# A fused eight-layer network on 8 cores: intermediates rewritten in PSUM, small operations with one tensor input, a power in place of an exponential, loads on two queues, and a new instruction order

## The chip, the cores and the metric

The kernel runs on all 8 cores of one Trainium2 chip, each core on its own 2 of 16 sequences; no core waits for another. The metric is the device time of the slowest core in microseconds (us), lower is better. A profile shows one execution. Engines are named as the profile names them: PE is TensorE (PEld its weight loads), ACT is ScalarE, DVE is VectorE, POOL is GpSimd, SP the engine that only issues DMAs here.

## What is computed

The input is (16, 256, 128) float32. Six residual layers follow each other, each on the layer-normalised rows:

```python
x = x + 0.5 * moe16(layernorm(x))      # "F0": 16 experts of width 88, top 2, softmax gates
x = x + mamba2(layernorm(x))           # "M": the mixer
x = x + 0.5 * moe16(layernorm(x))      # same weights as the first
x = x + 0.5 * moe8(layernorm(x))       # "F1": 8 experts of width 256 and a shared one, top 2, sigmoid gates
x = x + attention(layernorm(x))        # "A": 16 heads of 8, rope, alibi, causal
x = x + 0.5 * moe8(layernorm(x))
```

Every expert is `silu(x @ Wg) * (x @ Wu) @ Wd`, and all experts are computed for all tokens. The mixer forms `dt = softplus(u @ W)`, `A_t = dt * -exp(A_log)`, a 4-tap convolution over 384 channels with PReLU, decays `exp(segsum(A_t))` that mask a product of the states B and C, and multiplies with `gelu(u @ W_in2)` before a second layer norm and a projection.

## The kernel before

**Tiling.** A core holds its 512 rows as four tiles of 128 tokens (`x[:, t]`), two per sequence `q`. Weights and activations are split in a high and a low float16 part, and a product is three passes (hi hi, hi lo, lo hi). The high part is made by ACT, the low one by POOL or DVE.

**Expert steps.** The two expert layers of each kind are cut into 60 steps (`STEPS`): 6 per sequence and F0 layer (two tiles of 128 hidden units each, the last one half), 9 per sequence and F1 layer (one expert each). A step is: `A` and `U`, the gate and up products (L1324); `act` on ACT, Silu or Tanh (L793); with Tanh a further DVE operation `v` (L1042); in F0 `m` and the spread gates `G` (L1053, L1359) and `h` (L1072), in F1 only `h` (L1053); `hhi` on ACT (L802), `hlo` on POOL (L652), 128x512 each; `down` on PE (L1377); and the sum into `x`, `fsum` in F0 (L1080, once a layer and sequence), `gate` in F1 (L1094 for the shared expert, L1101 for the others). `BY_TANH` names seven Tanh steps, those that lie among exponentials.

**Rows and routing.** Each of 12 layer starts is `stats` (DVE, L953, L959, L962), `rstd` (POOL power, L619), `shift` (DVE, L976: `-mean * rstd`), `xn` (ACT, L770), `T` (PE transposes), `xhi`, `xlo`. The router's products go through DVE (`top`, `index`, `weights`, L993 to L1032) with a power on POOL between (L626). In F0, POOL then weights and sums the gate and cuts it into three bfloat16 parts in seven dependent operations (L640 to L645).

**PSUM.** The mixer's products go round three half banks (`ring`), in the order `MIX_ORDER`; a use may start when the use three before it in that order has been released. In this kernel the first reader of a product copies it to SBUF and releases the half bank, and the rest works on the copy: `bcc` (L815, ACT) before `bcv` (L1125, L1128), `xc` (L1133) before `xv` (L1137, L1138), `decay` (L828, ACT) before `mt` (L1151). The attention uses two 1024-column pairs in the order `PAIR_ORDER`; `project` is released by the second rope product (L1212), and the sum (L1220), the high part (L856) and the low part (L1223) work in SBUF.

**Softplus.** `dts` (L1111 to L1115) on DVE, Exp (L808) and Ln (L810) on ACT, `dts2` (L1118, L1120) on DVE, then the triangles `trid` on POOL (L662). The rate `exp(A_log)` is an Exp on ACT (L747). The functions of ACT need tables, and a change of function brings an ACT_TABLE_LOAD in front of the activation.

**Loads.** SP issues in this order: `x` of sequence 0, `ident`, `wr0`, `w1g` chunk 1, `x` of sequence 1, `w1u` 1, `w2` 0, the router's four small tensors, `w2` 1, 13 mixer loads (`convw`, 2304 KB, and `win1` among them, the broadcast `xbias` last), nine attention loads, and, once DVE has made the six low parts of the F0 weights, the F1 weights. ACT issues `w1g` 0, `w1u` 0 and `sel`. The first tap product (L1399, `tap`) waits for all 13 mixer loads.

**Order.** The order of each engine is written by hand as due times: the table `AT` (L337 to L470) holds for every step of every kind a time in us, `interleave` merges an engine's tracks by it, and the engine issues in that order. A due time does not start anything: each step still waits for its semaphores, and everything behind it on its engine waits with it. The last entries for `h`, `hhi` and `hlo` are 251.12, 251.9 and 252.62, the last of `stats` and `xlo` 226.07 and 231.29, and the last of `gate` 255.32.

## Time and profile before

| | us |
|---|---|
| median of 3 runs | 275.38 (275.04 to 276.66) |
| the profiled execution | 277.55 |
| its span on the slowest core, 2 | 275.8 |
| spans of all cores | 266.6 to 275.8 |
| busy in the span: PE, DVE, ACT, POOL | 225.0, 185.1, 156.7, 134.0 |

A span runs from a core's first instruction to its last; the 1.75 us between 275.8 and 277.55 lie around it. Busy is the time in which at least one instruction of the engine runs. Matmuls are pipelined, so one of 0.38 us can be followed by the next after 0.1 us. All rows are of core 2 where no other is named.

### The profile page before, as it was taken

The page shows a single profiled execution, that of the slowest core. Times are in us where ns is not written, and L with a number is a line of the kernel's source. Part 1 is how long each engine was busy: PE and PEld are TensorE (multiplying, and loading weights), DVE is VectorE, ACT ScalarE, POOL GpSimd, SP SyncE. Part 2 cuts the span into 40 slices and gives each one's busy share as a digit, 9 for nine tenths or more (in the row PEclk, how much of TensorE's full clock was granted, in tenths as well). Part 3 has the DMA queues.
Part 4 walks back from the last instruction along what each step waited for, and adds up shares of the span by engine and source line. Part 5 has one row for each costly group of instructions (what it writes and reads, how often), then busy time and mean ns, then how long its engine had stood idle before and what let it go on. Part 6 is the DMA issues. An engine that isn't in the chain of part 4 may idle for free. (4 is left out here: it accounts for less than half of the span.)

```text
span 275.8 us, 6321 instructions; the slowest of 8 cores (266.6 to 275.8 us)
## 1 busy us (share of the span) xinstructions
PE 225.0 (82%) x2398; PEld 173.2 (63%) x2398; DVE 185.1 (67%) x492; ACT 156.7 (57%) x265; POOL 134.0 (49%) x152
## 2 busy tenths in 40 slices
PE   0468698899387979869999799888968866999893
PEld 0236376678165758748799597665734445898782
DVE  2477555778746785768777787872584797568663
ACT  3346488998328744454665454768334485465450
POOL 3134348856833245547666444175211383356553
PEclk9999799999959898999999999996695995699999
DMA  6889791000000002200000000000000000000000
GB/s 149 252 224 281 202 388 48 0 2 0 1 2 0 0 0 73 83 2 4 0 2 0 4 2 0 2 0 2 2 0 4 0 5 2 0 2 2 20 2 19
DMA packets 7022, 12.29 MB, mean 45 GB/s; under 512 B 2256, under 2 KB 5072, under 8 KB 6480
## 3 DMA queue, kind: packets, MB, share of 16 engines
q1 hardware_dynamic: 6560, 11.00, 12.8%
q10 hardware_dynamic: 432, 0.88, 1.5%
q8 instruction: 19, 0.31, 0.5%
q14 instruction: 11, 0.09, 0.1%
HBM read 11.62 MB, written 0.26 MB: 43 GB/s over the span
## 5 line engine op out<-in xcount | busy, mean ns | idle before, releaser
L652 POOL TENSOR_TENSOR work_mem<-work_mem 128x512 f16<-128x512 f32 (+1 forms) x60 | 67.9, 1133 | 66.0 <-ACT work_mem L802 65.9
L802 ACT ACTIVATE work_mem<-work_mem 128x512 f16<-128x512 f32 (+1 forms) x60 | 36.7, 612 | 33.8 <-DVE work_mem L1053 19.2
L793 ACT ACTIVATE work_mem<-set 128x512 f32<-128x512 f32 (+1 forms) x60 | 34.6, 577 | 24.5 <-PE set L1324 19.8
L1053 DVE TENSOR_TENSOR work_mem<-work_mem,set 128x512 f32<-128x512 f32 (+1 forms) x53 | 35.5, 670 | 18.1 <-PE set L1324 16.5
L1377 PE MATMUL bO<-w2F1hi,work_mem 128*128 128x128 f16 x288 | 28.3, 222 | 2.5 <-DVE x L1101 2.4
L706 POOL TENSOR_TENSOR seq_mem<-work_mem,seq_mem 128x1024 f16<-128x1024 f32 x8 | 17.2, 2146 | 18.1 <-ACT seq_mem L884 18.1
L1101 DVE SCALAR_TENSOR_TENSOR x<-bO,rgate,x 128x128 f32<-128x128 f32 x64 | 19.4, 344 | 6.5 <-PE bO L1377 6.4
L1377 PEld LDWEIGHTS bO<-w2F1hi,work_mem 128*128 128x128 f16 x288 | 20.0, 99 | 4.3 <-DVE x L1101 3.3
L619 POOL TENSOR_TENSOR rstd<-vpe,neghalf 128x2 f32<-128x2 f32 x12 | 8.9, 738 | 28.1 <-DVE vpe L962 28.0
L1072 DVE TENSOR_TENSOR work_mem<-work_mem,set 128x512 f32<-128x512 f32 (+1 forms) x24 | 15.4, 641 | 6.4 <-PE set L1359 5.7
L1377 PE MATMUL bO<-w2F0hi,work_mem 128*128 128x128 f16 x176 | 16.9, 219 | 1.9 <-POOL work_mem L652 1.4
L1233 DVE TENSOR_REDUCE stage_mem<-set 128x8 f32<-128x1024 f32 x12 | 14.5, 1220 | 5.3 <-PE set L1491 5.2
L1324 PE MATMUL set<-xhi,w1gF1hi 128*128 128x256 f16 x72 | 14.7, 288 | 3.7 <-DVE work_mem L1042 3.7
L882 ACT ACTIVATE work_mem<-set 128x1024 f32<-128x1024 f32 x12 | 12.3, 1027 | 8.2 <-PE set L1491 8.2
L770 ACT ACTIVATE xn<-x,shift,rstd 128x128 f32<-128x128 f32 x24 | 10.5, 484 | 10.4 <-DVE shift L976 10.3
L1324 PE MATMUL set<-xhi,w1uF1hi 128*128 128x256 f16 x72 | 14.6, 287 | 1.8 <-DVE work_mem L1053 1.8
L1324 PE MATMUL set<-xhi,w1gF1lo 128*128 128x256 f16 x72 | 14.7, 288 | 0.0
L1324 PE MATMUL set<-xlo,w1uF1hi 128*128 128x256 f16 x72 | 14.5, 285 | 0.0
L1324 PE MATMUL set<-xlo,w1gF1hi 128*128 128x256 f16 x72 | 14.5, 285 | 0.0
L1324 PE MATMUL set<-xhi,w1uF1lo 128*128 128x256 f16 x72 | 14.5, 285 | 0.0
L1377 PEld LDWEIGHTS bO<-w2F0hi,work_mem 128*128 128x128 f16 x176 | 12.2, 98 | 3.4 <-POOL work_mem L652 1.7
L1377 PE MATMUL bO<-w2F1lo,work_mem 128*128 128x128 f16 x144 | 14.2, 222 | 0.0
(258 smaller groups left out, 580.3 us busy)
## 6 DMA issues: line engine op xcount, KB each, us to landing
conv_mem<-convw_dram SPq DMA_DIRECT2D x1, 2304.0 KB, 11.9
stage_mem<-w1g_dram SPq DMA_DIRECT2D x1, 1152.0 KB, 11.2
stage_mem<-w1u_dram SPq DMA_DIRECT2D x1, 1152.0 KB, 13.5
stage_mem<-w_dram SPq DMA_DIRECT2D x1, 1152.0 KB, 15.8
conv_mem<-spreadm_dram SPq DMA_DIRECT2D x1, 512.0 KB, 3.6
stage_mem<-w1g_dram SPq DMA_DIRECT2D x1, 448.0 KB, 8.9
stage_mem<-w1u_dram SPq DMA_DIRECT2D x1, 448.0 KB, 9.7
stage_mem<-w_dram SPq DMA_DIRECT2D x1, 448.0 KB, 5.1
```

Of the source, the lines that this page charges most:

```text
L652: pool.tensor_tensor(ehh[1][:, g % HHDEEP, 0:w], eh[:, g % HDEEP, 0:w], ehh[0][:, g % HHDEEP, 0:w], ALU.subtract)\
L706: pool.tensor_tensor(plo[:, n % PRING, :], pt[:, n % PTRING, :], phi[:, n % PRING, :], ALU.subtract).then_inc(S["plo_pool"], 1)
L770: ins = act.activation(xn[:, t, :], x[:, t, :], ACT.Identity, scale=rstd[:, t:t + 1], bias=shift[:, t:t + 1])
L793: act.activation(eact[:, g % 2, 0:st.width], gate_bank[:, 0:st.width], func, scale=scale).then_inc(S["e_act_ready"], 1)
L802: act.activation(ehh[0][:, g % HHDEEP, 0:w], eh[:, g % HDEEP, 0:w], ACT.Copy).then_inc(S["e_hhi_ready"], 1)
L882: act.activation(pt[:, n % PTRING, :], src, ACT.Exp, scale=AD ** -0.5)
L1053: return dve.tensor_tensor(dst, act_of(g), up, ALU.mult)
L1072: dve.tensor_tensor(dst, act_of(g), spread_gates[:, 0:st.width], ALU.mult).then_inc(S["e_h_ready"], 1)
L1101: ins = dve.scalar_tensor_tensor(row, down_half[:, t * P:(t + 1) * P], rgate[:, st.stage, t, e:e + 1], row, ALU.mult, ALU.add)
L1233: dve.tensor_reduce(dst, pair_of(q, name)[:, :].rearrange("p (h k) -> p h k", k=P), AX, ALU.max, negate=True)\
L1324: ins = nc.tensor.matmul(dst[:, half * SEQ:(half + 1) * SEQ], W[name, st.kind][p][:, t * P:(t + 1) * P], xs[r][:, tok], start=n == 0 and h ...
L1377: ins = nc.tensor.matmul(down_half[:, t * P:(t + 1) * P], ehh[p][:, g % HHDEEP, half * SEQ + t * P:half * SEQ + (t + 1) * P], W["w2", st.k ...
```

## The change

- SP loads both halves of `x` first, then `convw` and `win1` ahead of the other mixer loads, on a semaphore of their own for which alone the first tap waits; `wr1` and `rb` come after the mixer loads; ACT's queue takes `experts`, `identb` and `w2` chunk 1.
- The exponential of softplus and the rate are powers of e on POOL (`step_powers`, `mixer_rate`).
- `bc`, `xc`, `seg0`, `seg1` and `project` are rewritten in their banks and released by their last reader; `dt` too, until `dd` is made. `spread1`, which takes the pair of `project`, now starts after `qklo`.
- The shift is one `tensor_scalar` per tile with a pointer scalar. The gates are four `tensor_scalar` (compare with the index, multiply with the weight, both pointer scalars) and one reduction on DVE; POOL only cuts the parts, in four operations.
- `yoff` comes before `yd`, `first4` before `second0`. `BY_TANH` is a list of seven steps, and `high_probabilities` is new but runs over an empty list.
- Nearly all due times change. The last entries are now: `h`, `hhi`, `hlo` 233.94, 234.67, 235.35; `stats`, `xlo` 211.41, 216.02; `gate` 237.64. The nine late high pieces (`latehi`) are due 38.0 to 62.36, where three of nine were due before 37; `tap` 0 is due 24.71 (24.63 before).

```diff
-        ROUTER = [("experts", experts), ("identb", identb), ("wr1", wr["F1"]), ("rb", rb)]
-        MIXER_LOADS = [("wdt", wdt), ("win2", win2), ("w3", w3), ("lng", lng), ("lnb", lnb), ("slope", slope), ("alog", alog), ("win1", win1),
-                       ("convw", convw), ("tri", tri), ("later", later), ("bcbias", bcbias), ("xbias", xbias)]
+        ROUTER, LATE_ROUTER = [("experts", experts), ("identb", identb)], [("wr1", wr["F1"]), ("rb", rb)]
+        MIXER_LOADS = [("wdt", wdt), ("win2", win2), ("w3", w3), ("lng", lng), ("lnb", lnb), ("slope", slope), ("alog", alog),
+                       ("tri", tri), ("later", later), ("bcbias", bcbias), ("xbias", xbias)]
...
-        MIX_ORDER = ["dt", "bc", "xc", "cum", "g", "seg0", "seg1", "u2", "yd", "yoff", "hnT", "my"]
-        PAIR_ORDER = ["project", "spread0", "spread1", "first0", "first1", "first2", "max0", "first3", "second0", "first4", "first5",
+        MIX_ORDER = ["dt", "bc", "xc", "cum", "g", "seg0", "seg1", "u2", "yoff", "yd", "hnT", "my"]
+        PAIR_ORDER = ["project", "spread0", "spread1", "first0", "first1", "first2", "max0", "first3", "first4", "second0", "first5",
...
+        def dt_part(q, n):
+            c = 2 * ST * HEADS * n
+            return ring_of(("dt", q))[:, c:c + ST * HEADS].rearrange("p (t h) -> p t h", t=ST)
...
-            "fsum": [37.68, 65.25, 105.3, 124.09],
...
-            "madd": [72.31, 96.32],
...
-            "rope": [151.01, 184.32],
...
-            "slo": [155.79, 188.78],
...
-            "add": [191.99, 225.63],
...
+            "fsum": [36.66, 61.29, 98.51, 113.68],
...
+            "mpow": [44.21, 68.21],
...
+            "madd": [67.33, 88.15],
...
+            "rope": [140.96, 172.84],
...
+            "slo": [146.87, 178.58],
...
+            "add": [180.82, 210.45],
...
-            sp.dma_start(x[:, 0:ST, :], x_dram[:, 0]).then_inc(x_loaded[0], 16)
+            for q in range(NSEQ):
+                sp.dma_start(x[:, q * ST:(q + 1) * ST, :], x_dram[:, q]).then_inc(x_loaded[q], 16)
             load(sp, "ident", ident, ident_loaded)
             load(sp, "wr0", wr["F0"], wr0_loaded)
             load_first(sp, "w1g", 1)
-            sp.dma_start(x[:, ST:2 * ST, :], x_dram[:, 1]).then_inc(x_loaded[1], 16)
             load_first(sp, "w1u", 1)
             load_first(sp, "w2", 0)
-            for n, dst in ROUTER:
-                load(sp, n, dst, router_loaded)
-            load_first(sp, "w2", 1)
+            load(sp, "convw", convw, conv_loaded)
+            load(sp, "win1", win1, conv_loaded)
             for n, dst in MIXER_LOADS:
                 load(sp, n, dst, mixer_loaded)
+            for n, dst in LATE_ROUTER:
+                load(sp, n, dst, late_router_loaded)
...
-                    for k in range(2):
-                        chain(pool.tensor_tensor(eq[:, k, :, :], eq[:, k, :, :], fgw[:, q, :, k:k + 1].broadcast_to([P, ST, E0]), ALU.mult))
-                    chain(pool.tensor_tensor(gate[:, :, :], eq[:, 0, :, :], eq[:, 1, :, :], ALU.add))
-                    chain(pool.tensor_copy(part[0], gate[:, :, :]))
-                    chain(pool.tensor_tensor(gres[:, :, :], gate[:, :, :], part[0], ALU.subtract))
+                    chain(pool.tensor_copy(part[0], gate[:, q]))
...
+                pool.tensor_tensor(rate[:, :], euler[:, :, :].rearrange("p t k -> p (t k)"), alog[:, :], ALU.pow).then_inc(S["rate_ready"], 1)
...
+                pool.tensor_tensor(de[:, t, :], euler[:, 0:1, 0:1].broadcast_to([P, ST, HEADS]), dtc[:, t, :], ALU.pow).then_inc(S["e_ready"], 1)
...
+            for n, dst in ROUTER:
+                load(act, n, dst, router_loaded)
+            load_first(act, "w2", 1)
...
-                act.activation(de[:, t, :], dtc[:, t, :], ACT.Exp).then_inc(S["e_ready"], 1)
                 act.wait_ge(S["e_ready"], q + 1)
-                act.activation(sp_[:, t, :], de[:, t, :], ACT.Ln, bias=1.0).then_inc(S["sp_ready"], 1)
+                act.activation(dt_part(q, 1), de[:, t, :], ACT.Ln, bias=1.0).then_inc(S["sp_ready"], 1)
...
-                act.activation(bcc[q][:, :], ring_of(("bc", q))[:, 0:SEQ], ACT.Identity, scale=1.0 / CS, bias=bcbias[:, 0:1])\
-                   .then_inc(ring_sem(("bc", q)), 1)
+                bank = ring_of(("bc", q))[:, 0:SEQ]
+                act.activation(bank, bank, ACT.Identity, scale=1.0 / CS, bias=bcbias[:, 0:1]).then_inc(S["bc_biased"], 1)
...
-                    dve.scalar_tensor_tensor(shift[:, t], mv[:, t, 0], -1.0, rstd[:, t], ALU.mult, ALU.mult).then_inc(S["r_shift_ready"], 1)
+                    for t in seq_tiles(q):
+                        ins = dve.tensor_scalar(shift[:, t:t + 1], mv[:, t, 0:1], rstd[:, t:t + 1], -1.0, ALU.mult, ALU.mult)
...
-                    for n in range(2):
-                        ch.add(dve.tensor_tensor(eq[:, n, :, :], experts[:, 0:ST, 0:e], rtopf[:, :, n:n + 1].broadcast_to([P, ST, e]), ALU.is_equal))
...
+                        ch.link(dve.tensor_scalar(rgw[:, :, 1], rpout[:, :, 0], 1.0, None, ALU.add))
+                        ch.link(dve.reciprocal(rgw[:, :, 0], rgw[:, :, 1]))
+                        for t in range(ST):
+                            ch.add(dve.tensor_scalar(rgw[:, t, 1:2], rpout[:, t, 0:1], rgw[:, t, 0:1], None, ALU.mult))
...
+                    for t in range(ST):
+                        for n in range(2):
+                            ch.add(dve.tensor_scalar(req[:, t, 0:e, n], experts[:, 0, 0:e], rtopf[:, t, n:n + 1], rgw[:, t, n:n + 1],
+                                                     ALU.is_equal, ALU.mult))
                     ch.join()
-                    dve.tensor_tensor(rgate[:, s, :, :], req[:, 0, :, :], req[:, 1, :, :], ALU.add).then_inc(S["e_weights"], 1)
+                    dst = gate[:, q] if kind == "F0" else rgate[:, s, :, :]
+                    dve.tensor_reduce(dst, req[:, :, 0:e, :], AX, ALU.add).then_inc(S["e_weights"], 1)
...
-                dve.scalar_tensor_tensor(xc[:, :, :], ring_of(("xc", q))[:, :].rearrange("p (t c) -> p t c", t=ST), 1.0 / CS,
-                                         xbias[:, :].unsqueeze(1).broadcast_to([P, ST, INNER]), ALU.mult, ALU.add).then_inc(ring_sem(("xc", q)), 1)
+                xc = ring_of(("xc", q))[:, :].rearrange("p (t c) -> p t c", t=ST)
+                dve.scalar_tensor_tensor(xc, xc, 1.0 / CS, xbias[:, :].unsqueeze(1).broadcast_to([P, ST, INNER]), ALU.mult, ALU.add)\
+                   .then_inc(S["xc_biased"], 1)
                 yield AT["xv"][q]
-                ring_wait(dve, ("xc", q), 1)
-                ch.link(dve.tensor_scalar(xneg[:, :, :], xc[:, :, :], 0.0, slope[:, 0:1], ALU.min, ALU.mult))
-                dve.scalar_tensor_tensor(xv[q][:, :, :], xc[:, :, :], 0.0, xneg[:, :, :], ALU.max, ALU.add).then_inc(S["xs_val"], 1)
+                dve.wait_ge(S["xc_biased"], q + 1)
+                ch.link(dve.tensor_scalar(xneg[:, :, :], xc, 0.0, slope[:, 0:1], ALU.min, ALU.mult))
+                dve.scalar_tensor_tensor(xv[q][:, :, :], xc, 0.0, xneg[:, :, :], ALU.max, ALU.add).then_inc(ring_sem(("xc", q)), 1)
...
-                    ring_wait(dve, (f"seg{t}", q), 1)
-                    d = decay[q][:, t, :].rearrange("p (h l) -> p h l", l=P)
-                    dve.tensor_tensor(d, d, gm[:, q * ST + t, :].unsqueeze(1).broadcast_to([P, HEADS, P]), ALU.mult).then_inc(S["mt_ready"], 1)
+                    dve.wait_ge(S["decay_ready"], ST * q + t + 1)
+                    use = (f"seg{t}", q)
+                    dve.tensor_tensor(mt[q][:, t, :].rearrange("p (h l) -> p h l", l=P), ring_of(use)[:, :].rearrange("p (h l) -> p h l", l=P),
+                                      gm[:, q * ST + t, :].unsqueeze(1).broadcast_to([P, HEADS, P]), ALU.mult).then_inc(ring_sem(use), 1)
...
-                dve.tensor_tensor(qk[:, :, :], rope[:, :, 0, :], rope[:, :, 1, :], ALU.add).then_inc(S["qk_summed"], 1)
+                dve.wait_ge(S["roped"], 2 * (q + 1))
+                dve.tensor_tensor(src[:, :, 0, :], src[:, :, 0, :], rope[:, :, :], ALU.add).then_inc(S["qk_summed"], 1)
                 yield AT["qklo"][q]
                 dve.wait_ge(S["part_hi"], q + 1)
-                dve.tensor_tensor(qks[q][:, :, 1, :], qk[:, :, :], qks[q][:, :, 0, :], ALU.subtract).then_inc(S["part_lo"], 1)
...
-                            pe.wait_ge(mixer_loaded, ALL_MIXER)
+                            pe.wait_ge(conv_loaded, 32)
...
-                        pe.wait_ge(S["xs_val"], q + 1)
-                        pe.wait_ge(S["mt_ready"], ST * (q + 1))
+                        for other in ("xc", "seg0", "seg1"):
+                            ring_wait(pe, (other, q), 1)
...
-                pe.wait_ge(S["part_lo"], q + 1)
+                pair_wait(pe, q, "project", 1)
```

## Rows read from the trace of the kernel before

**Rows 1.** The page, busy time by engine: busy us (share of the span) xinstructions.
```profile
PE 225.0 (82%) x2398; PEld 173.2 (63%) x2398; DVE 185.1 (67%) x492; ACT 156.7 (57%) x265; POOL 134.0 (49%) x152
```

**Rows 2.** Single lines of DVE (min/median/max ns, first and last start), and the chain.
```profile
L1080 DVE SCALAR_TENSOR_TENSOR x<-bO,x x4: 417/422/426, 44.6 to 133.9; 128x256 f32<-128x256 f32 x4
...
L1182 DVE TENSOR_TENSOR x<-x,set x2: 422/422/422, 80.8 to 107.0; 128x256 f32<-128x256 f32 x2
...
L1255 DVE TENSOR_TENSOR x<-x,bT x2: 420/421/422, 202.6 to 243.4; 128x256 f32<-128x256 f32 x2
...
272.90 0.35 DVE x L1101
```

**Rows 3.** Busy by stretch, core 2: length, busy PE PEld DVE ACT POOL, clock, DMA, GB/s.
```profile
0.00:44.60 44.60, 28.35 (x195) 18.80 (x196) 22.50 (x73) 25.04 (x46) 17.27 (x40) 0.96 0.79 238
44.60:80.80 36.20, 27.84 (x244) 21.97 (x242) 26.69 (x57) 26.29 (x46) 25.41 (x22) 0.92 0.01 1
80.80:107.00 26.20, 22.60 (x154) 16.82 (x150) 18.40 (x55) 15.52 (x25) 9.70 (x16) 0.85 0.00 1
107.00:133.90 26.90, 23.70 (x280) 19.69 (x277) 20.02 (x67) 13.09 (x27) 15.68 (x23) 1.00 0.13 41
133.90:202.60 68.70, 63.12 (x797) 49.74 (x794) 49.07 (x122) 40.04 (x64) 33.06 (x28) 0.93 0.01 2
202.60:243.40 40.80, 32.61 (x425) 22.98 (x424) 28.03 (x59) 21.84 (x31) 16.11 (x11) 0.79 0.01 2
243.40:275.80 32.40, 26.77 (x319) 23.18 (x317) 20.38 (x65) 14.92 (x28) 16.74 (x15) 1.00 0.03 10
```

**Rows 4.** Timelines (start, us, line, [idle before]): DVE and PE core 2, PE core 3.
```profile
11.56 0.49 DVE L953 BATCH_NORM_STATS2 stats<-x 128x6 f32<-128x128 f32 x2 [3.56 <-DMA x<-x_dram]
...
30.13 3.75 PE L1399 MATMUL set<-conv_mem,win 128*128 128x384 f32 x6 [2.45 <-DMA xbias<-xbias_dram]
...
28.04 2.10 PE L1399 MATMUL set<-conv_mem,win 128*128 128x384 f32 x6
```

**Rows 5.** Groups by line and shape, ScalarE: xcount | busy us, mean ns | idle before.
```profile
L793 ACT ACT_TABLE_LOAD x4 | 5.1, 1283 | 0.1
...
L808 ACT ACT_TABLE_LOAD x2 | 2.6, 1283 | 0.0
L810 ACT ACT_TABLE_LOAD x2 | 2.6, 1283 | 0.0
...
L747 ACT ACT_TABLE_LOAD x1 | 1.3, 1283 | 0.0
```

**Rows 6.** Groups by line and shape, POOL: the router's power.
```profile
L626 POOL TENSOR_TENSOR rpout<-euler,rpin 128x4 f32<-128x4 f32 x4 | 4.0, 1005 | 0.3
```

**Rows 7.** DVE: single lines, a group with its mean, timeline; then PE's timeline.
```profile
L976 DVE SCALAR_TENSOR_TENSOR shift<-mv,rstd x12: 147/154/1453, 6.8 to 246.0; 128x2 f32<-128x2 f32 x12
...
L1030 DVE TENSOR_TENSOR req<-req,rgw x8: 161/172/1791, 129.9 to 257.5; 128x16 f32<-128x16 f32 x8
...
L1030 DVE TENSOR_TENSOR req<-req,rgw 128x16 f32<-128x16 f32 x8 | 4.5, 597 | 0.4
...
L1053 DVE TENSOR_TENSOR work_mem<-work_mem,set x53: 414/686/690, 17.2 to 269.2; 128x512 f32<-128x512 f32 x50, 128x256 f32<-128x256 f32 x3
...
224.79 1.76 DVE L1027 TENSOR_SCALAR rgw<-rpout 128x4 f32<-128x4 f32 x1
...
229.71 0.61 PE L1324 MATMUL set<-xhi,w1gF1hi 128*128 128x256 f16 x2 [3.50 <-DVE work_mem L1042]
```

**Rows 8.** Timeline of DVE, second mixer.
```profile
86.65 0.68 DVE L1133 SCALAR_TENSOR_TENSOR work_mem<-set,xbias 128x512 f32<-128x512 f32 x1
...
88.22 1.35 DVE L1138 SCALAR_TENSOR_TENSOR seq_mem<-work_mem,seq_mem 128x512 f32<-128x512 f32 x1
```

**Rows 9.** Busy time of one line by stretch: L732, then L612.
```profile
0.00:44.60 44.60, 2.51 (x3) 0.96 0.79 238
...
0.00:44.60 44.60, 2.26 (x2) 0.96 0.79 238
```

More of the change, by code:

```diff
@@ L232, in build @@
         mpad = conv_mem.take([P, ST, 4, P], F16)
-        rope = stage_mem.take([P, 2, 2, SEQ])
+        rope = stage_mem.take([P, 2, SEQ])
         qks = [stage_mem.take([P, 2, 2, SEQ], F16) for _ in range(NSEQ)]
@@ L482, in build @@
         DVE_PHI = []
[L484 to L485 removed]
+        BY_TANH = [10, 11, 42, 43, 44, 45, 46]
         def f0_steps(g):
@@ L875, in probabilities @@
                         wait_plo(act, n - PTRING)
-                        if n >= PRING:
+                        if n >= PRING and n not in DVE_PHI:
                             act.wait_ge(S["pv_done"], n - PRING + 1)
```

318 lines of the change are left out of this document (160 added, 158 removed), and 62 rows, old and new, of the table AT.

## Prediction

> **What bounds the kernel now.** I read the page first, then where the layers end on the slowest core, then the busy time of each engine between those ends, then the waits and single operations. The page [rows 1] shows TensorE busy in 82% of the span, but that is no bound: its busy time counts matmuls in flight, and in the seven stretches between layer ends [rows 3] it is busy in 64% to 92% of the time, with DVE, ScalarE and POOL below it. What costs is how the five in-order instruction streams wait for each other. That order is written out: the table `AT` holds a due time for every step, each engine issues by it, and its times can be laid beside the trace. The metric is the slowest core, core 2, so I read its rows.
>
> **The due times against the trace.** Layer ends are marked by one DVE sum each [rows 2]. Between these marks, in us:
>
> stretch: due before / traced / due after
> start to `fsum` 0: 37.7 / 44.6 / 36.7
> to `madd` 0: 34.6 / 36.2 / 30.7
> to `madd` 1: 24.0 / 26.2 / 20.8
> to `fsum` 3: 27.8 / 26.9 / 25.5
> to `add` 0: 67.9 / 68.7 / 67.1
> to `add` 1: 33.6 / 40.8 / 29.6
> to the last `gate`: 29.7 / 29.5 / 27.2
>
> So the table said 255.3 and the chip took 272.9 to the same instruction, 17.6 more. The differences are +6.9, +1.6, +2.2, -0.9, +0.8, +7.2, -0.2: two stretches hold 14.1 of the 17.6. The table of the changed kernel says 237.6, 17.7 less. The question is how much of that the chip gives. It is a plan and not a measurement, so each part below is priced from rows, and the plan is used for the sum of all the reordering, which no single row can price.
>
> **Loads.** Today the first tap product waits for all 13 mixer loads, the last of them a broadcast; on core 2 TensorE sat idle 2.45 us for it, and the product then took 3.75 us, where core 3 did it without the wait in 2.10 us [rows 4]. The slowest core thus lost 2.45 + 1.65 = 4.1 us. After the change the tap waits only for `convw` and `win1`, which are issued ahead of the small loads, while `w2` chunk 1 and the router's tables move to ScalarE's queue. I take the 4.1 us as gained (bounds: 0, if `convw` itself is the late one, and 4.1). The second half of `x` is issued second instead of fifth on SP; today its statistics start at 11.56 us after 3.56 us of waiting [rows 4]. Late weights still wait for all six low parts, and SP's attention loads still stand ahead of them; the first use of the late weights is now due at 38.0, after `fsum` 0, so I cost that at nothing, up to 2 us if they land late.
>
> **Tables and powers.** Three Exp activations leave ScalarE: the rate, and one per sequence in softplus. Each function change costs a table load of 1.28 us [rows 5]: L808's two go, L747's one goes, and with it one of L793's four, which only brought Silu back. That is 4 x 1.28 = 5.1 us less on ScalarE. The Exp and the Ln of softplus each loaded a table [rows 5], so taking the Exp away saves its 1.28. The Trainium skill (ScalarE: Activation LUTs, Table sets: the hidden batching unit) says that ln followed by exp needs only one load, because one set holds both. The trace disagrees here: by the page the two softplus loads would have been one already, and the saving 2 x 1.28 = 2.6 less, which would put the forecast below at 257.8. In their place POOL does a power of 8 elements per partition; one of 4 takes 1.0 us [rows 6], so I bound it by 1.0 and 2.0 and take 1.6. It stands on the path from step sizes to the triangles. Against the Exp's table load of 1.28 alone it saves nothing in latency; the gain is ScalarE's free time. Queued behind it on POOL are the low products.
>
> **Small operations.** A small DVE operation takes 0.15 to 0.17 us, but one on SBUF that starts while POOL works on a large SBUF tile ends only when POOL does: the shift has median 154 and maximum 1453 ns, the gate product 172 and 1791, while the large product with one operand in PSUM has median 686 and maximum 690 [rows 7]. In the second attention layer L1027, 4 elements, took 1.76 us and the gate product behind it 1791 ns, 1.6 us too much each, and TensorE then stood idle 3.50 us [rows 7]. The change writes the shift and the gate products with one tensor input and pointer scalars. If they escape the hold: 1.3 for each held shift (two of twelve) and 8 x (597 - 172) ns = 3.4 us for the gates, 6.0 us of DVE time; else nothing. Of the two 1.6 us holds only the second goes, since L1027 stays as it is, so I credit 1.6 in that stretch and leave the shifts in today's excess. The Trainium skill (SBUF — State Buffer, Who interferes with whom) speaks against this part: `tensor_scalar` itself may take the port pair that DVE shares with POOL. By this page the new gate operations would be held as before and the forecast would be that of the pointer rival, 256.8; no row shows a pointer-scalar operation of this size starting under a large POOL tile. Counts grow a little: two shifts for one and four gate products for four, small against the rest.
>
> **Intermediates in PSUM.** Operations with an operand in PSUM are not held [rows 7], and take the same 0.69 us. But the bank comes free later: `xc` is now released by L1138's successor instead of L1133's, 2.24 us later in this trace [rows 8]. There are five such holds per sequence (`bc`, `xc`, `seg0`, `seg1`, `project`). What hides them is TensorE's other work due in between; the next user of each bank mostly needs the same result anyway (`yd` needs both `mt`). The lengthening for `project`, whose bank `spread1` needs, stands in the new due times (from `rope` to `slo` 4.8 before, 5.9 after). I take no more; bounds 0 and 10 x 2.24 = 22.4.
>
> **Gates on POOL, and the order.** The gate parts of each F0 stage lose three of seven POOL operations, and DVE sums the gate itself; what that gives stands in the new due times. The same holds for `yoff` ahead of `yd`, for `first4` ahead of `second0`, and for the seven Tanh steps, of which there are seven before and after: they cost the same DVE operations in other places. `high_probabilities` issues nothing, as `DVE_PHI` is empty.
>
> **A check on the second stretch.** It is due 30.7 us. ScalarE was busy 26.3 there [rows 3]; the three late high pieces of the first stretch (2.5 us [rows 9], and as much again for their scaled copies of the same size) move in, one table load of 1.3 goes: 30.0. POOL: 25.4, plus two late low pieces 2.3 [rows 9], the power 1.6, one bias sum 0.7: 30.0. Both would be 98% busy, which in-order engines that wait for each other won't reach. I give it 33.5.
>
> **The sum.** Due times after, with the excess of today where its cause stays:
> 36.7 + 2.8 (6.9 less 4.1) = 39.5; 33.5; 20.8 + 2.2 = 23.0; 25.5; 67.1 + 0.8 = 67.9; 29.6 + 5.6 (7.2 less 1.6; the granted clock of 0.79 [rows 3] stays) = 35.2; 27.2. Sum 251.8. Add 0.9, since part of the shortening is only that delays are entered smaller (first rival): 252.7. To the end of the span 2.9 (275.8 - 272.9), around it 1.75 (277.55 - 275.8): 257.35 against 277.55 for the profiled execution, 20.2 less. That execution lies 2.17 above the median of the runs shown, 275.38, so the forecast is 275.38 - 20.2 = **255.2 us**.
>
> **The rivals.**
> *Re-costing.* The plan is shorter mostly because it assumes shorter delays. In the last step `h` to `hhi` to `hlo` went from 0.78 + 0.72 to 0.73 + 0.68, in the last layer start `stats` to `xlo` from 5.22 to 4.61: 60 steps x 0.09 and 12 starts x 0.6 are 12.6 of 17.7 us. Then only loads and tables pay: 275.4 - 4.1 - 5.1 = 266.2. For: the engines were never full, and a tighter plan does not make an operation shorter. Against: `fsum` 3 to the end was traced at the due times within 1 us outside one stretch. 0.22.
> *Pointer scalars are held all the same*, as the page's rule has it: 1.6 comes back, 256.8. 0.15.
> *The excess was mostly blocking and late loads*, and goes: 237.6 + 2.8 + 2.8 + 2.9 + 1.75 - 2.17 = 245.7. 0.10.
> *Banks* (the other side). TensorE's queue stops at a held bank and the expert products behind it stop too; each exposed hold costs 2.24, and the product after it runs slow as the tap did, 1.65: 3.9 each. All ten: 294. It ends slower than before once more than 20.2 / 3.9 = 5 of 10 are exposed, in the two mixers. 0.05.
> *Half of it* (re-costing, and two exposed holds): 266.2 + 7.8 = 274.0, no change. 0.03.
> The forecast itself: 0.45.
>
> **Range and chances.** The likeliest case is 255.2. From 247 to 267 lie the forecast, the pointer rival and re-costing, with their fringes some 0.8; below it half of the fast case, above it the last two. Within 1% (2.75 us, about what a measurement of this kernel tells from no change) lies 0.04, beyond it slower 0.05, faster 0.91.
>
> **What would show it.** Marks near 39.5, 73, 96, 121.5, 189.4, 224.6 and 251.8. Ten table loads instead of 14. The first tap product before 28 us on every core. Gate and shift operations never above 0.3 us, or the pointer rival holds. ScalarE and POOL near 90% between the first two marks. If banks matter, TensorE waits at L1447's, L1458's and L1512's successors on DVE's `mt`, `xv` and `qklo`. It would be wrong if the late weights, now all behind `fsum` 0, push everything in the mixer, or if the clock stays low longer.

## The result, and the profile after

| | before | after |
|---|---|---|
| median of 21 runs each, us | 275.04 | 276.85 |
| ratio, 95% interval | | 1.0066 (1.0042 to 1.0090) |
| the profiled execution | 277.55 | 276.85 |
| its span on the slowest core | 275.8 (core 2) | 275.1 (core 0) |
| spans of all cores | 266.6 to 275.8 | 271.9 to 275.1 |
| median core: span, granted clock | 269.4, 0.943 | 273.7, 0.925 |

The changed kernel is 0.7% slower; 255.2 was forecast. In some executions the cores of one die run longer at a lower granted clock: the ratios leave these out, and so do the times of the kernel before in the experiments, while the other medians take all runs (without them e5 would be 0.7 us lower, e6 0.5, the others at most 0.3).

The slowest core hides what happened. In the profiled execution before, one core stood 5 us above the next; after, all eight lie within 3.2 us, and the median core needs 4.3 us more. So I compare the median core from here on: each mark is the end of the same DVE sum as in [rows 2], taken on every core, and the middle of the eight.

| stretch, us | before | after | due before, after | forecast (slowest core) |
|---|---|---|---|---|
| start to `fsum` 0 | 41.8 | 45.2 | 37.7, 36.7 | 39.5 |
| to `madd` 0 | 36.2 | 32.5 | 34.6, 30.7 | 33.5 |
| to `madd` 1 | 25.1 | 22.9 | 24.0, 20.8 | 23.0 |
| to `fsum` 3 | 26.9 | 28.5 | 27.8, 25.5 | 25.5 |
| to `add` 0 | 68.6 | 72.9 | 67.9, 67.1 | 67.9 |
| to `add` 1 | 38.7 | 39.7 | 33.6, 29.6 | 35.2 |
| to the last `gate` | 29.7 | 29.7 | 29.7, 27.2 | 27.2 |

The two mixer stretches gained 5.9 us, about as forecast. Everything else, forecast shorter, came out longer or unchanged: +3.4 at the start, +1.6 to `fsum` 3, +5.3 from there to `add` 1.

The page of the changed kernel, busy time and granted clock (which answers to [rows 1]):

```profile
PE 224.4 (82%) x2398; PEld 173.2 (63%) x2398; DVE 192.5 (70%) x520; ACT 151.2 (55%) x258; POOL 135.0 (49%) x143
...
PEclk9997999999687999889999999985795999599999
```

DVE worked 7.4 us more, though it was meant to work less. The marks and the two rewritten small operations on core 0 (minimum, median and maximum ns, first and last start; compare [rows 2, 7]):

```profile
L1095 DVE SCALAR_TENSOR_TENSOR x<-bO,x x4: 411/416/425, 44.7 to 130.3; 128x256 f32<-128x256 f32 x4
...
L1200 DVE TENSOR_TENSOR x<-x,set x2: 420/420/421, 77.2 to 100.9; 128x256 f32<-128x256 f32 x2
...
L1279 DVE TENSOR_TENSOR x<-x,bT x2: 410/413/416, 202.8 to 242.7; 128x256 f32<-128x256 f32 x2
...
L986 DVE TENSOR_SCALAR shift<-mv,rstd x24: 199/204/214, 8.9 to 245.9; 128x1 f32<-128x1 f32 x24
...
L1043 DVE TENSOR_SCALAR req<-experts,rtopf,rgw x32: 279/289/2166, 18.8 to 258.4; 128x16 f32<-128x16 f32 x16, 128x8 f32<-128x8 f32 x16
...
270.65 0.62 DVE x L1116 x2
```

The stretches on core 0 (columns as in [rows 3]):

```profile
0.00:44.70 44.70, 27.23 (x197) 19.29 (x198) 27.54 (x83) 18.41 (x39) 14.57 (x33) 0.96 0.80 224
44.70:77.20 32.50, 27.59 (x242) 21.87 (x241) 21.77 (x57) 28.27 (x47) 28.53 (x24) 0.90 0.05 20
77.20:100.90 23.70, 20.72 (x155) 15.16 (x152) 17.60 (x59) 13.44 (x22) 10.00 (x14) 0.92 0.01 1
100.90:130.30 29.40, 26.50 (x279) 20.97 (x277) 23.11 (x74) 14.12 (x28) 15.78 (x20) 0.94 0.11 37
130.30:202.80 72.50, 63.58 (x792) 49.94 (x792) 49.60 (x124) 40.06 (x64) 32.58 (x27) 0.91 0.01 2
202.80:242.70 39.90, 33.09 (x431) 23.43 (x432) 31.09 (x62) 22.65 (x32) 17.93 (x12) 0.83 0.01 2
242.70:275.10 32.40, 25.71 (x315) 22.55 (x311) 21.83 (x67) 14.27 (x26) 15.60 (x14) 1.00 0.03 9
```

ScalarE and POOL reached 28.3 and 28.5 us in the second stretch of 32.5, where the forecast's check had said 30.0 of 33.5. The groups of ScalarE, POOL and DVE that answer to [rows 5 to 7]:

```profile
L804 ACT ACT_TABLE_LOAD x3 | 3.8, 1283 | 0.1
...
L819 ACT ACT_TABLE_LOAD x2 | 2.6, 1283 | 0.0
...
L690 POOL TENSOR_TENSOR de<-euler,dtc 128x8 f32<-128x8 f32 x2 | 3.3, 1644 | 1.1 <-DVE dtc L1127 1.0
...
L1043 DVE TENSOR_SCALAR req<-experts,rtopf,rgw 128x8 f32<-128x8 f32 x16 | 8.9, 625 | 0.4
...
L1043 DVE TENSOR_SCALAR req<-experts,rtopf,rgw 128x16 f32<-128x16 f32 x16 | 4.5, 346 | 0.4
```

Ten table loads, as forecast, and a power of 8 elements at 1.64 us, as bounded. But the new gate operations (L1043, which compare and multiply in one) take 8.9 + 4.5 = 13.4 us in 32 instructions. Before, DVE took 4.5 us for the products of F1 (L1030, 8 instructions) and 1.2 + 1.0 for the comparisons (L1018, 16 instructions); the products of F0 were POOL's. The shift never passes 214 ns here; the gates go up to 2166.

### The profile page after: what moved, and what is told of

Its sections match the earlier page's. It is cut to its first block, busy times and chain, and to the rows that moved or that the text cites. A ratio compares the mean times of both kernels' runs of the same rounds, so it can differ in the third digit from the quotient of the medians.

```text
span 275.1 us, 6331 instructions; the slowest of 8 cores (271.9 to 275.1 us)
## 1 busy us (share of the span) xinstructions
PE 224.4 (82%) x2398; PEld 173.2 (63%) x2398; DVE 192.5 (70%) x520; ACT 151.2 (55%) x258; POOL 135.0 (49%) x143
## 4 chain that ended last, share of the span: by engine, by line
PE 40%; DVE 29%; issue 9%; ACT 9%; DVEq 7%; DMA 3%; POOL 1%; SPq 0%; ACTq 0%; POOLq 0%
PE set L1348 16%; PE bO L1401 7%; DVEq L912 6%; DVE work_mem L1068 6%; DVE stage_mem L1248 3%; DMA wr<-wr_dram 3%; DVE req L1043 2%; DVE x L1116 2%; PE set L1294 2%; PE set L1536 2%; PE set L1511 2%; DVE work_mem L1087 1%; PE set L1423 1%; PE set L1471 1%; ACT work_mem L804 1%
## 5 line engine op out<-in xcount | busy, mean ns | idle before, releaser
L813 ACT ACTIVATE work_mem<-work_mem 128x512 f16<-128x512 f32 (+1 forms) x60 | 36.8, 615 | 44.1 <-DVE work_mem L1068 30.6
L804 ACT ACTIVATE work_mem<-set 128x512 f32<-128x512 f32 (+1 forms) x60 | 34.6, 576 | 26.2 <-PE set L1348 17.5
L1308 PE MATMUL bT<-ident,xn 128*128 128x128 f32 x20 | 5.1, 347 | 11.9 <-ACT xn L781 11.8
## 6 DMA issues: line engine op xcount, KB each, us to landing
stage_mem<-w1u_dram SPq DMA_DIRECT2D x1, 1152.0 KB, 13.4
```

The costliest lines, as they stand in the source:

```text
L804: act.activation(eact[:, g % 2, 0:st.width], gate_bank[:, 0:st.width], func, scale=scale).then_inc(S["e_act_ready"], 1)
L813: act.activation(ehh[0][:, g % HHDEEP, 0:w], eh[:, g % HDEEP, 0:w], ACT.Copy).then_inc(S["e_hhi_ready"], 1)
```

## The experiments

Times are medians of each kernel's 4 to 12 runs. The runs were made in batches, and the kernel before, run beside each, moved: 273.0 us beside e1 to e4, 272.8 beside e5 to e7 and h1, 276.2 beside e9 to e12, 274.5 beside e13 to e16, 275.1 beside e17 and e18, and 275.0 beside the changed kernel. A difference to the changed kernel's 276.85 compares two batches, so by these figures it is uncertain by 1 to 2 us. So ratios to the kernel before are given too (the changed kernel's is 1.007), and the marks of the traces. "Half-speed time" is 2 x (1 - granted clock) x span, median core: 30.8 us before, 41.1 after. Stretches come from each run's profiled execution, median core.

### The order and the operations, each alone

**e1_old_order**: the changed kernel with the old due times.

```diff
-            "fsum": [36.66, 61.29, 98.51, 113.68],
+            "fsum": [37.68, 65.25, 105.3, 124.09],
...
-        BY_TANH = [10, 11, 42, 43, 44, 45, 46]
+        BY_TANH = [9, 10, 11, 12, 42, 43, 44]
```

> The changed kernel with the due times and the order of the kernel before; all operations, loads and PSUM uses stay new (the power of the rate at 32.32, of softplus at 46.4 and 74.4, Ln at 47.7 and 75.5; yoff stays ahead of yd). Theory O, that the new order is what gives back the gain (later start, longer second half with a slower TensorE clock): 268 to 272, the stretch from fsum 3 to the last gate back near 137 us on the median core instead of 142. Theory P, that the new operations (gates with pointer scalars, banks held longer) cost it: 277 to 281, no better than the changed kernel.

281.4, ratio to the kernel before 1.031 (1.027 to 1.036).

**e2_new_order**: the kernel before with the new due times and orders.

```diff
-        MIX_ORDER = [..., "u2", "yd", "yoff", "hnT", "my"]
+        MIX_ORDER = [..., "u2", "yoff", "yd", "hnT", "my"]
```

> The kernel before with the due times and orders of the changed one (Exp and Ln of softplus together at the time of the power, 44.21 and 68.21; the same seven Tanh steps); its loads and operations stay old. Theory O: 278 to 283, since the order costs and the parts that save are missing. Theory P: 268 to 273.

290.2, ratio 1.064 (1.054 to 1.074).

Both theories fall, since each half alone is worse than either kernel. With the new operations the new order is worth 4.6 us; with the old ones it costs 17.3. The new operations cost 8.5 us in the old order and save 13.4 in the new one. Of e2's loss 8.1 us lie between `fsum` 0 and `madd` 0 (44.3 against 36.2 before, and 32.5 after): there TensorE on core 3 waited once for 5.0 us for the step sizes that Exp and Ln bring. So the fair question is what each part costs within each order.

### The loads

**e3_old_loads** (on the changed kernel) and **e4_new_loads** (on the one before):

```diff
-            for q in range(NSEQ):
-                sp.dma_start(x[:, q * ST:(q + 1) * ST, :], x_dram[:, q]).then_inc(x_loaded[q], 16)
+            sp.dma_start(x[:, 0:ST, :], x_dram[:, 0]).then_inc(x_loaded[0], 16)
             load(sp, "ident", ident, ident_loaded)
             load(sp, "wr0", wr["F0"], wr0_loaded)
             load_first(sp, "w1g", 1)
+            sp.dma_start(x[:, ST:2 * ST, :], x_dram[:, 1]).then_inc(x_loaded[1], 16)
```

> The changed kernel with the load order of the kernel before (all on SP but w1g 0, w1u 0 and sel; x of sequence 1 after w1g 1; the first tap still waits for convw and win1 alone). If the loads make the first stretch 3.4 us longer (ident, wr0 and w1u 0 landing later behind the second half of x): fsum 0 near 42 and 273 to 274. If the order does: fsum 0 stays near 45 and the time within 1 us of 276.9.

> The kernel before with nothing changed but the loads (order, queues, and the first tap waiting for convw and win1 alone). Forecast's step: the slowest core gains 4.1 us, 271.3. If the new load order costs at the start: 276 to 278, with the first gate product (L1324) about 1.5 us later.

e3: 280.4; `fsum` 0 at 48.2 instead of 45.2. e4: 273.7, ratio 1.001 (0.997 to 1.005). The new loads are worth 3.5 us in the new order (3.0 of them at `fsum` 0), which is written for them, and nothing measurable in the old one. The 4.1 us that the forecast credited were those of one core in one execution: in the profiled execution before, TensorE idled ahead of the first tap for 2.45 us on core 2, 1.29 and 0.54 us on two others and not at all on five; in e4 no core idles there, and another core (core 3, 273.3 us) is the slowest.

### The bank of `project`

**e5_oo_noproj** (on e1) and **e7_noproj** (on the changed kernel): project is copied out and released by the second rope product again.

```diff
-                    dst = src[:, :, 0, :] if k == 0 else rope[:, :, :]
-                dve.tensor_tensor(src[:, :, 0, :], src[:, :, 0, :], rope[:, :, :], ALU.add).then_inc(S["qk_summed"], 1)
-                dve.tensor_tensor(qks[q][:, :, 1, :], src[:, :, 0, :], qks[q][:, :, 0, :], ALU.subtract).then_inc(pair_sem(q, "project"), 1)
+                dve.tensor_tensor(qk[:, :, :], rope[:, :, 0, :], rope[:, :, 1, :], ALU.add).then_inc(S["qk_summed"], 1)
+                dve.tensor_tensor(qks[q][:, :, 1, :], qk[:, :, :], qks[q][:, :, 0, :], ALU.subtract).then_inc(S["part_lo"], 1)
```

> e1_old_order (all new operations in the old order, 281.4) with project alone copied out to SBUF again and released by the second rope product. Bank theory: the product spread1 behind it no longer waits for qklo (2.88 us of idle TensorE in one place of e1, 1.17 in another) and the clock stays up; fsum 3 to add 0 falls from 74.3 by 4 to 6 us, time 276 to 278. Rival, the small operations cost it: no change, 281.

> The changed kernel (new order) with project alone copied out to SBUF again. If the new order has made room for the longer hold (spread1 due after qklo): 276 to 277.5, no change. If the hold still costs in the new order: 273 to 275, gained between fsum 3 and add 0.

e5: 279.2; the stretch to `add` 0 fell from 74.2 to 69.6. In e1 the product `spread1` had waited for `qklo` (timeline of TensorE, e1_old_order, core 3):

```profile
199.40 1.01 PE L1504 MATMUL set<-conv_mem,identh 128*128 128x256 f16 x4 [2.88 <-DVE stage_mem L1212]
```

In e7 nothing moved (276.9; 72.8 against 72.9): the new order does the other work first. The bank rival's mechanism is thus real, at 2.88 and 1.17 us in two places of e1, where the order is not made for it. Only `project` was tried; the four banks of the mixer were not.

### Small operations and powers

**e6_oo_nosmall** (on e1), **e12_nosmall** and **e11_nopow** (on the changed kernel). The first pair of lines is from e6 and e12, which also put the gates back; the second is e11's:

```diff
-                        ins = dve.tensor_scalar(shift[:, t:t + 1], mv[:, t, 0:1], rstd[:, t:t + 1], -1.0, ALU.mult, ALU.mult)
+                    dve.scalar_tensor_tensor(shift[:, t], mv[:, t, 0], -1.0, rstd[:, t], ALU.mult, ALU.mult)
...
-                pool.tensor_tensor(de[:, t, :], euler[:, 0:1, 0:1].broadcast_to([P, ST, HEADS]), dtc[:, t, :], ALU.pow)
+                act.activation(de[:, t, :], dtc[:, t, :], ACT.Exp)
```

> e1_old_order with the shift and the gates as before (one operation with two tensor inputs for the shift, comparison and product with broadcast inputs, POOL multiplies and sums the gates of F0). Bank theory: 280.5 to 281.5, small. Rival: 276 to 278, with the F0 stretches (fsum 0 to 1, 30.6, and fsum 2 to 3, 20.0) each about 1 us shorter.

> The changed kernel (new order) with the shift and the gates as before. The gate operations with pointer scalars are held by POOL as the ones before were (28 of 53 starts under POOL's large tiles took 1.1 us or more), so: no gain from them, 276 to 278. If the forecast's 6 us of DVE time had come: 279 or more.

> The changed kernel (new order) with the rate and the softplus exponential back on ScalarE (the rate at 32.32, Exp and Ln together at 46.88 and 69.28), 14 table loads instead of 10. If the powers are what lets the new order win in the mixer (fsum 0 to fsum 1 took 26.0 with them and 36.6 in e2 without): that stretch grows by 3 us or more, time 280 to 285. If the order alone does it: 277.5 to 279, the 5 us of ScalarE's time partly hidden.

e6: 280.6 against 281.4 for e1, too small a difference for these runs. e12: 279.4, 2.5 us above the changed kernel, but its ratio of 1.010 (1.005 to 1.015) overlaps the changed kernel's 1.007 (1.004 to 1.009). So the small operations may save up to 2.5 us in the new order, where I had expected nothing; that is not clear of noise. Its trace shows the shift in its old form held again (groups of e12, then of the changed kernel, core 0):

```profile
L991 DVE SCALAR_TENSOR_TENSOR shift<-mv,rstd 128x2 f32<-128x2 f32 x12 | 6.6, 550 | 2.6 <-POOL rstd L626 2.5
...
L986 DVE TENSOR_SCALAR shift<-mv,rstd 128x1 f32<-128x1 f32 x24 | 3.9, 205 | 2.1 <-POOL rstd L625 2.1
```

The held shifts of core 0 start at 47.95, 75.20 and 183.90, in the two stretches that are longer in e12 (to `madd` 0 35.3 us against 32.5, to `add` 0 74.8 against 72.9); that they are the reason is argued from the place. The new shift escapes the hold, the new gates do not. e11: 281.2 (four runs of 280.2 to 283.6), so the powers save about 4.4, with 1.8 and 2.6 us more in the two mixer stretches without them. From `fsum` 0 to `fsum` 1 it took 27.7 us against 26.1, less than the 3 us expected.

### A mixture of orders

**h1**: old due times up to `fsum` 0 and behind `fsum` 3, new ones between, `project` in SBUF.

```diff
-            "madd": [67.33, 88.15],
+            "madd": [68.35, 89.17],
...
-            "add": [180.82, 210.45],
+            "add": [182.6, 216.24],
```

> A mixture: the new operations but for project, which is in SBUF as before; due times of the kernel before up to fsum 0 and behind fsum 3, of the changed kernel between. If each stretch takes what it took where its order stood (median core 41.8, 83.9, 137.1): span 265 to 266 on the median core, 270 to 272 in time, faster than both. If the stretches do not add (orders and operations fit only together): 274 or more.

272.9, ratio 1.000 (0.996 to 1.003); span 267.3, between the two expectations. The start (41.2) came as expected, the middle took 85.0 instead of 83.9 and the second half 138.7 instead of 137.1 us. Kept there, the new order is the better one in the mixers; the old one is the better one at both ends.

### TensorE's clock

**e9_fill**: matmuls that compute nothing used, where TensorE waits.

```diff
+            def keep_busy(bank, n):
+                for _ in range(n):
+                    nc.tensor.matmul(bank[:, 0:P], ident[:, :], ident[:, :], start=True, stop=True)
...
+                        if s == 0:
+                            keep_busy(idle_bank, 12)
...
+                    if k == A_ROWS[1]:
+                        wait_gate_bank(pe, 42)
+                        keep_busy(gate_bank, 6)
```

> The changed kernel with 29 added matmuls (128x128 f32, ident by ident, into banks that nothing holds then) where TensorE waits and its clock falls soon after: 12 ahead of the first gatesT, 5 ahead of the second maximum's wait in the first attention, 6 ahead of the transpose of the second attention's rows, 6 ahead of the last pv of the first attention. Nothing else changes. Clock theory (half-speed time of 41 us a core against 31 before, and 13.6 us of it in the 24.0 us before add 0, is what the second half lost): half-speed time falls to 25 to 32, the stretch before add 0 to 21 or less, time 273 to 275. Rival, the chain of steps costs it and the clock only follows: half-speed time may fall, time stays within 1 us of 276.9 or rises.

273.1, ratio 0.987 (0.970 to 1.003): work was added and the kernel became 3.8 us faster. Its four runs took 272.5 to 275.4, where none of the changed kernel's is below 275.7. Stretches before `add` 0 and behind it on core 3, before, after and in e9 (columns as in [rows 3]), first the kernel before:

```profile
180.90:198.70 17.80, 15.11 (x233) 10.80 (x232) 9.42 (x21) 10.82 (x15) 6.35 (x5) 0.81 0.01 2
198.70:237.20 38.50, 30.43 (x425) 21.46 (x424) 28.05 (x59) 21.79 (x31) 15.97 (x11) 0.87 0.01 2
```

The changed kernel:

```profile
177.00:200.20 23.20, 17.43 (x254) 12.53 (x248) 10.41 (x24) 13.39 (x18) 9.12 (x6) 0.71 0.01 2
200.20:240.00 39.80, 33.08 (x431) 23.43 (x432) 31.04 (x62) 22.62 (x32) 17.93 (x12) 0.83 0.01 2
...
180.80:191.00 10.20, 8.50 (x94) 5.23 (x95) 1.95 (x4) 8.85 (x12) 7.00 (x5) 0.50 0.00 1
232.00:238.80 6.80, 6.80 (x82) 5.62 (x81) 3.29 (x7) 3.44 (x6) 3.94 (x3) 0.50 0.01 2
```

And e9:

```profile
177.00:199.00 22.00, 19.48 (x298) 15.59 (x295) 10.88 (x26) 13.47 (x19) 9.82 (x6) 0.92 0.01 3
199.00:237.00 38.00, 30.47 (x420) 21.68 (x419) 31.37 (x60) 22.32 (x33) 17.04 (x12) 0.87 0.01 2
```

After, the part from the second F1 stage to `add` 0 took 23.2 us at a granted clock of 0.71; with the added matmuls it took 22.0 at 0.92 (21 or less was expected), though its busy time is larger. The last two rows of the changed kernel are two stretches that ran at 1.2 GHz throughout. Ahead of the first, DVE's cast behind a maximum ran under a low probability of POOL, and TensorE stood idle twice (timelines of the changed kernel, core 3):

```profile
176.29 2.13 POOL L719 TENSOR_TENSOR seq_mem<-work_mem,seq_mem 128x1024 f16<-128x1024 f32 x1 [4.82 <-ACT seq_mem L894]
...
177.19 1.29 DVE L1212 CAST conv_mem<-stage_mem 128x16 f16<-128x16 f32 x1
...
179.13 0.40 PE L1551 MATMUL set<-identh,conv_mem 128*128 128x128 f16 x4 [1.15 <-DVE conv_mem L1215]
...
182.15 0.69 PE L1308 MATMUL set<-ident,xn 128*128 128x128 f32 x2 [1.51 <-ACT xn L781]
```

What followed was a chain that nothing covers (rows, `project`, rope, spread, first scores of the second sequence), whose matmuls ran at half speed. Half-speed time: 28.5 us in e9, 41.1 after.

### The start

**e10_start**:

```diff
-            "rhi": [7.54],
-            "rlo": [8.93],
-            "stats": [4.9, 6.51, 37.13,
+            "rhi": [8.8],
+            "rlo": [9.3],
+            "stats": [4.9, 8.0, 37.13,
```

> The changed kernel with four due times of the start moved: the router weights' high part behind the first normalised rows (7.54 to 8.8; it waits for wr0, 0.97 us on ScalarE), its low part to 9.3, the second statistics behind the first shift (6.51 to 8.0; 1.29 us of waiting for x on DVE), its power to 8.2. If these two waits in front of the first rows make the start late: first gate product 1.2 to 2 us earlier, fsum 0 at 43 to 44 instead of 45.2, time about 275.5. If something later bounds fsum 0 (gate parts, taps): fsum 0 within 0.5 of 45.2.

275.9, ratio 0.997 (0.993 to 1.002); `fsum` 0 at 43.6 instead of 45.2, and the last `gate` at 270.3 instead of 271.4. What it removed (timeline of the changed kernel, core 3, DVE, ScalarE and TensorE):

```profile
7.81 0.49 DVE L963 BATCH_NORM_STATS2 stats<-x 128x6 f32<-128x128 f32 x2 [1.29 <-DMA x<-x_dram]
...
9.60 0.22 ACT L754 ACTIVATE wrs<-wr 128x16 f16<-128x16 f32 x1 [0.97 <-DMA wr<-wr_dram]
...
9.72 0.86 ACT L781 ACTIVATE xn<-x,shift,rstd 128x128 f32<-128x128 f32 x2
...
10.73 0.66 PE L1308 MATMUL bT<-ident,xn 128*128 128x128 f32 x2 [10.73 <-ACT xn L781]
...
21.14 0.37 PE L1338 MATMUL bT<-identb,gparts 128*128 128x128 bf16 x2 [3.38 <-issue]
...
22.88 0.64 PE L1348 MATMUL set<-xhi,w1uF0lo 128*128 128x256 f16 x2
```

`x` of sequence 1, now second in the queue, is waited for ahead of the first shift, and `wr0`, now behind it, ahead of the first normalised rows. TensorE begins at 10.73; in e10 at 8.82. The last two lines show the same stretch's second loss: 3.38 us of waiting, for gate parts that POOL ends at 21.04, and products of 256 columns then taking 0.63 us at 1.2 GHz instead of 0.39.

### The gates under POOL

In the changed kernel (core 3, timelines of DVE, POOL and TensorE):

```profile
224.63 4.21 POOL L719 TENSOR_TENSOR seq_mem<-work_mem,seq_mem 128x1024 f16<-128x1024 f32 x2 [2.98 <-PE bT L1620]
224.81 4.45 DVE L1043 TENSOR_SCALAR req<-experts,rtopf,rgw 128x8 f32<-128x8 f32 x4
...
230.21 0.68 DVE L1067 SCALAR_TENSOR_TENSOR work_mem<-work_mem,set 128x512 f32<-128x512 f32 x1
...
230.94 0.39 PE L1348 MATMUL set<-xhi,w1uF1hi 128*128 128x256 f16 x2 [3.29 <-DVE work_mem L1067]
```

Four gate operations, started while POOL makes two low probabilities (4.21 us for both), take 4.45 us and end just behind them; two of the four, of 1.98 and 2.17 us, are nearly all of it. `v` (L1067) stands behind them on DVE, TensorE waits 3.29 us for it, and then runs at 1.2 GHz for 6.8 us from 232.0 on (the last window of the section on the clock).

**e13_gates_early**, and **e16_before_early** with the same move on the kernel before (238.22 to 235.85):

```diff
-            "weights": [..., 200.68, 223.08],
+            "weights": [..., 200.68, 221.25],
```

> The changed kernel with one due time moved: the gates of the last stage from 223.08 to 221.25, right behind their indices, so that they run before POOL's two low probabilities (2.1 us each) and not under them. Hold theory (the four gate operations took 4.45 us under POOL's 4.21, TensorE then stood idle 3.29 and its clock fell for 6.8 us): L1043's four operations take 2 us or less, the idle goes, add 0 to add 1 falls from 39.7 to 37 or less, time 272.5 to 275. Rival, the step behind is late for another reason: within 1 us of 276.9.

> The kernel before with the gates of its last stage moved ahead of one low probability (238.22 to 235.85). Hold theory: its hold there (1.77 + 1.99 us, 3.62 us of idle TensorE) shrinks by about 2 us and the clock falls less: 271.5 to 274. Rival: 275.

e13: 279.0; e16: 275.1, ratio 1.003 (0.998 to 1.007). I had taken the wrong stage: the held gates are those of the third F1 stage (due 200.68), not of the fourth. They were held for 4.46 us as before, and the fourth stage's gates, now early, made DVE wait: the last stretch grew from 29.7 to 31.5. In e16 too the last stretch grew, to 31.0. That shows what the spacing of this step is worth, and nothing on the hold.

**e17_gates6_early**:

```diff
-            "weights": [..., 200.68, 223.08],
+            "weights": [..., 197.0, 223.08],
```

> The changed kernel with the gates of the stage that ran under POOL (the third F1 stage, step 42 on) moved from 200.68 to 197.0; e13_gates_early had moved those of the stage behind it, and its trace shows this stage's gates held for 4.46 us as before. Hold theory: L1043's four operations take 1.2 us or less here, TensorE's idle of 3.29 us goes or halves, add 0 to add 1 falls from 39.7 by 1.5 to 3, time 273.5 to 275.5. Rival, nothing hangs on DVE's being late there: 276 to 277.5.

273.7, ratio 0.995 (0.992 to 0.999); the stretch from `add` 0 to `add` 1 fell from 39.7 to 35.1, more than the 1.5 to 3 us expected. The same operations in e17 (timeline of DVE and POOL, core 3):

```profile
223.61 0.87 DVE L1017 TENSOR_SCALAR req<-experts,rtopf,rgw 128x8 f32<-128x8 f32 x4
...
226.19 4.43 POOL L693 TENSOR_TENSOR seq_mem<-work_mem,seq_mem 128x1024 f16<-128x1024 f32 x2 [2.98 <-ACT seq_mem L868]
```

0.87 us instead of 4.45: they are done 1.7 us before POOL's low probabilities start. TensorE's wait of 3.29 us is gone, and on this core the granted clock stays up to `add` 1. One due time was worth 3.2 us.

### All three together

**e14_combined**, **e15_h1_filled** (both with the wrong stage's gates), **e18_combined6**:

> The changed kernel with the added matmuls of e9_fill, the start of e10_start and the gates of e13_gates_early together, and 10 more added matmuls (3, 2 and 2 ahead of the first three scores of the second attention, 3 ahead of its first maximum's wait). If the three causes (clock, start, hold) are separate they add: 276.9 - 3.8 - 1.0 - 3 = 269 to 271. If they are one: 272 to 273.5.

> h1 (272.9) with its gates of the last stage moved ahead of POOL's low probabilities in the same way (228.83 to 226.5) and 36 added matmuls where TensorE waits (8 ahead of the third gate product, 4 ahead of the second up product, one each ahead of four scores, 3 and 2 at two maxima, 3 at the last pv, 3 ahead of the rows of the third F1 stage, 3 ahead of one score, those behind row 9 left out). Clock theory: half-speed time from 37.5 to under 28, time 268 to 270.5. If h1's order leaves no clock to be won: 271.5 to 273.

> e14_combined (273.8) with the gates of the last stage back at 223.08, which had cost 1.8 us behind add 1, and those of the third F1 stage at 197.0. If clock, start and hold are separate and add: 269.5 to 271.5, half-speed time under 25. If the hold is only the clock again: 271.5 to 272.5.

e14: 273.8; e15 (30 added matmuls, not the 36 of its text): 273.2; e18: **267.7, ratio 0.974 (0.969 to 0.980)**. e18 is the changed kernel with e9's and ten more added matmuls, e10's start and e17's gates. It beats the kernel before by 2.6% and the changed one by 9.2 us, slightly more than the 3.8 + 1.0 + 3.2 = 8.0 of the parts. By the marks at the last `gate` the parts are 4.1, 1.1 and 3.3 and the whole 9.0; by the ratios the parts come to 4.1% and the whole to 3.2%. So they add roughly; what the ten further matmuls give is not shown. Its cores:

```profile
core 0: 264.9 us, clock 0.962
core 1: 263.2 us, clock 0.978
core 2: 265.3 us, clock 0.965
core 3: 264.3 us, clock 0.962
core 4: 264.5 us, clock 0.968
core 5: 263.4 us, clock 0.967
core 6: 265.4 us, clock 0.964
core 7: 265.9 us, clock 0.957
```

Half-speed time is 18.8 us on the median core, and the stretches `add` 0 to `add` 1 and `fsum` 3 to `add` 0 take 34.1 and 70.5. e14 differs from e18 in the two gate stages alone, and is 6.1 us slower; its gates of the third F1 stage are held as before. In h1's order the added matmuls brought nothing (272.9 to 273.2), but that run has the misplaced gates too, so it settles little.

## Why the prediction was wrong

**Right.** Ten table loads; the power at 1.64 us for 1.6; `madd` 0 and `madd` 1 stretches 32.5 and 22.9 for 33.5 and 23.0; ScalarE and POOL busy in 87% and 88% of the second stretch, for the "near 90%" of the forecast. The shift escaped the hold.

**The step that failed is the sum**: due times after, plus today's excess. The due times shortened by 17.7 us and the excess over them did not stay. On the median core it was 267.1 - 255.3 = 11.8 us at the last `gate` before and 271.4 - 237.6 = 33.8 after, 22.0 more. Of these the runs show, by time:

- 3.2 us: the gates held under POOL (e17). The forecast credited pointer scalars with 1.6 us in this stretch and with 6.0 us of DVE time in all. The shift did escape; the gates took 6.7 us of DVE more than the comparisons and products before (13.4 against 1.2 + 1.0 + 4.5). The reading "four gate products for four" held for F1 alone: in F0 DVE took over products that POOL had made in 1.9 us. The pointer rival had the mechanism and priced it at 1.6; the hold in this place grew from 1.76 + 1.79 us to 4.45. The Trainium skill (SBUF — State Buffer, Who interferes with whom) says that `tensor_scalar` can take the shared port pair. The traces agree for the gates of 8 elements; of the 192 new shifts of all cores, one element each, 48 started under a large tile of POOL and none took more than 216 ns.
- 3.8 us: the clock (e9; 5 us by the ratios). The forecast kept the 0.79 of one stretch and priced no new fall elsewhere; that the clock might "stay low longer" stands at its end, without a price.
- 1.0 us in time, 1.6 at `fsum` 0: two waits at the start (e10). The other 1.8 of the 3.4 us that the start lost are not explained by it. "The second half of `x` is issued second instead of fifth" stood there without a cost; that `ident` and `wr0` move behind it, and that the order puts two steps that need them ahead of the first rows, was not followed.

With all three gone e18 still ends 262.4 - 237.6 = 24.8 us behind its due times, 13.0 more than the kernel before. That is the size of the re-costing rival: 12.6 us of the shorter plan are delays that were only entered smaller. It had 0.22 and deserved most of the weight; that its term is the rest is argued from this match and not shown by a run of its own. Its own figure, 266.2, fails too, since it credits the loads.

**Loads.** The credit of 4.1 us came from the one core that was slowest in one execution. e4 shows that the loads alone give nothing measurable. The sign set for it failed as well: the first tap product was to start before 28 us on every core, and it started at 30.6 to 32.4 (27.6 to 30.1 before).

**Banks.** The rival's mechanism exists (2.88 and 1.17 us in e1) but not for `project` in the kernel as changed (e7), as the forecast said.

**Half of it** came nearest (274.0, no change), but through the wrong pair: re-costing plus banks, where it was re-costing plus holds and the clock.

What stays open: the stretch to `fsum` 3 took 26.8 to 26.9 us where operations and order are both old, and 27.8 to 29.3 in every kernel where either is new, e2 (28.7) and e1 (28.1) included. Undoing the small operations (27.8 in e6), the powers (29.3 in e11) or `project` (28.5 in e7) did not bring it back; the rewriting of the mixer's banks was not undone in any run.

## What to carry to other kernels

A hand-made schedule and the operations it schedules are one thing: either alone cost 8 to 17 us here, so parts must be measured inside the order that they will live in. A shorter plan is not a shorter kernel; set its delays against traced ones before summing it, and use the median core rather than the slowest. And look for the few places where one late small operation idles TensorE: its clock falls behind such a wait and the loss goes on after it, while one moved due time or a handful of empty matmuls gets it back.

## What the runs showed of the hardware

- Added work made the kernel faster: 29 matmuls of nothing, -3.8 us (e9), and the granted clock from 0.925 to 0.947 on the median core.
- A DVE `tensor_scalar` with two pointer scalars on 8 elements a partition in SBUF is held while POOL works on a 128x1024 tile: 4.45 us for four, against 0.87 (e17). The same operation on a single element a partition (the shift) took at most 216 ns, while the shift in its old form took 550 on average (e12).
- The casts of 16 elements behind the maxima are held in the same way: L1212 took 1.29 us at 177.19 in the changed kernel, where it takes 0.19 otherwise, and TensorE waited 1.15 us for what follows it, ahead of the half-speed stretch at 180.8.
